# Chunks 2 and 3 of the last layer normalised by token during the last units, and a new order of the work between the layers

**Profile.** One profiled execution on the slowest core, in us unless ns is written; L12 is line 12 of the kernel. 1 busy time (PEld: TensorE's weight loads), 2 busy tenths in 40 slices (PEclk: granted clock), 3 DMA queues, 4 the chain that ended last, 5 costly groups with the idle time before them and its releaser, 6 DMA issues.

```text
span 2027.4 us, 25169 instructions; the slowest of 8 cores (2019.1 to 2027.4 us)
## 1 busy us (share of the span) xinstructions
PE 1890.9 (93%) x8796; PEld 854.6 (42%) x8796; DVE 1020.0 (50%) x1355; ACT 207.8 (10%) x327; POOL 145.8 (7%) x234
## 2 busy tenths in 40 slices
PE   2379999999999999999899899999999999999993
PEld 0134444444444444444344344444444444444442
DVE  1333555545555545658655785233335656633255
ACT  0000000000000000010101100000001010000014
POOL 1200000000000000013111000000000000000000
PEclk9889999999999999999999899999999999999995
DMA  9998888888888888998728254354455868853419
GB/s 156 180 186 136 127 111 111 110 122 120 117 111 109 111 121 121 136 190 179 173 66 142 59 103 88 76 104 78 85 108 134 179 160 186 192 97 67 83 47 285
DMA packets 125549, 256.68 MB, mean 127 GB/s; under 512 B 18544, under 2 KB 84336, under 8 KB 113008
## 3 DMA queue, kind: packets, MB, share of 16 engines
q0 software_dynamic: 27936, 154.22, 46.2%
q1 hardware_dynamic: 65232, 67.29, 19.4%
q10 hardware_dynamic: 32256, 33.57, 5.3%
HBM read 333.71 MB, written 58.72 MB: 194 GB/s over the span
## 4 chain that ended last, share of the span: by engine, by line
PE 86%; DVE 6%; DMA 4%; issue 1%; ACT 1%; ACTq 1%; POOL 0%; DVEq 0%; SPq 0%; POOLq 0%
PE pm L465 83%; DMA X<-xk 2%; DVE X L619 2%; DVE tmp L615 2%; DMA wt<-w 1%; ACT X L815 1%; PE pm L441 1%; PE ph L406 1%; DMA wt<-wb 1%; DVE stg L573 1%; ACTq L819 1%; DMA ovB<-X 1%; DVE bs L531 0%; PE pstB L392 0%; PE pstA L390 0%
## 5 line engine op out<-in xcount | busy, mean ns | idle before, releaser
L465 PE MATMUL pm<-X,wt 128*128 128x512 bf16 x8192 | 1809.8, 381 | 81.8 <-DVE wt L546 46.9
L465 PEld LDWEIGHTS pm<-X,wt 128*128 128x128 bf16 x8192 | 803.8, 98 | 1067.0 <-issue 115.6
L569 DVE SCALAR_TENSOR_TENSOR stg<-pm,bat,ovB 128x512 bf16<-128x512 f32 x128 | 96.1, 751 | 403.4 <-PE pm L465 352.7
L796 ACT ACTIVATE sq<-stg 128x512 f32<-128x512 bf16 x192 | 121.0, 630 | 1271.5 <-DVE stg L569 886.6
L592 DVE TENSOR_TENSOR S<-S,sq 128x512 f32<-128x512 f32 x230 | 159.2, 692 | 22.6 <-issue 3.1
L531 DVE TENSOR_REDUCE bs<-ovA 128x2 f32<-128x2048 bf16 x64 | 143.5, 2278 | 14.7 <-DMA ovA<-mask 14.7
L573 DVE SCALAR_TENSOR_TENSOR stg<-pm,bft,X 128x512 bf16<-128x512 f32 x64 | 48.0, 750 | 186.9 <-PE pm L441 178.9
L573 DVE SCALAR_TENSOR_TENSOR X<-pm,bft,X 128x512 bf16<-128x512 f32 x64 | 48.1, 751 | 185.0 <-PE pm L441 184.1
L584 DVE TENSOR_TENSOR S<-S,stg 128x512 f32<-128x512 f32 x168 | 116.4, 693 | 29.4 <-DVE stg L569 19.4
L256 POOL DMA_DIRECT2D wt<-wb x64 | 34.1, 532 | 808.7 <-PE pm L441 779.0
L245 POOL DMA_DIRECT2D ovA<-mask x64 | 34.0, 531 | 717.1 <-DVE bs L531 716.3
(11 more groups left out here) (67 smaller groups left out, 281.0 us busy)
## 6 DMA issues: line engine op xcount, KB each, us to landing
wt<-wb POOLq DMA_DIRECT2D x64, 1056.0 KB, 9.2
ovA<-mask POOLq DMA_DIRECT2D x64, 512.0 KB, 8.0
wt<-w POOLq DMA_DIRECT2D x32, 1024.0 KB, 15.1
X<-xk POOLq DMA_DIRECT2D x32, 512.0 KB, 39.5
ovB<-X SPq DMA_DIRECT2D x512, 32.0 KB, 7.4
rdr<-stg ACTq DMA_DIRECT2D x128, 128.0 KB, 8.4
X<-rdr SPq DMA_DIRECT2D x32, 512.0 KB, 9.9
out<-ovA SPq DMA_DIRECT2D x64, 256.0 KB, 6.4
```

Source lines behind the costliest of these rows:

```text
L465: mm = t.matmul(bank[:, :], w[:, kt * 128:(kt + 1) * 128], xt(tc, kt), start=(kt == 0), stop=(ph == 0 and kt == KT - 1))
L569: v.scalar_tensor_tensor(dst, bank[:, :], bat[:, n:n + 1], xres[i % NXR], ALU.add, ALU.add).then_inc(s_evict, 1)
L796: sc.activation(sq[i % NSQ][:, :], src, AF.Square).then_inc(s_sq, 1)
```

**Starting point.**

- median of 3 runs: 2030.08 us (2028.75 to 2379.0)
- the profiled execution: time 2028.95 us, span 2027.4 us
- spans of the 8 cores: 2019.1 to 2027.4 us
- mean granted TensorE clock: 0.971 to 0.978 of full
- PE busy: 1890.9 us (93%)
- DVE (VectorE) busy: 1020.0 us (50%)
- ACT (ScalarE) busy: 207.8 us (10%)
- DMA: 256.68 MB, mean 127 GB/s

**Task.**

```python
def _layernorm(x, eps=1e-5):
    m = jnp.mean(x, axis=-1, keepdims=True)
    v = jnp.var(x, axis=-1, keepdims=True)
    return (x - m) / jnp.sqrt(v + eps)

# x: (4, 4096, 4096) f32, tokens by features
w = weight * (mask block of 32x32 has any 1)          # 4096 x 4096
x = _layernorm(x + x @ w.T + bias_a)                  # layer 1
logits = x @ Wr.T                                     # 8 experts
p, i = top_k(softmax(logits), 2); p = p / sum(p)      # scattered to (T, 8): wts
h = einsum('ti,eri->ter', x, A)                       # rank 16
lora = einsum('ter,te,eor->to', h, wts, Bm) * 2.0
x = _layernorm(x + x @ Wb.T + bias + lora)            # layer 2
```

**Patch.** Last layer: the last four tiles of chunk 3 are done in two halves of 256 tokens (units 253 to 256 and 257 to 260). Chunk 2 gets no feature-wise finish any more: its sums by token and its 32 turned groups are put between the matmuls of units 254 to 260, through the banks ph, pstA and pstB. All 64 groups of chunks 2 and 3 are finished in one pass each, even ones by ScalarE and odd ones by VectorE, and SyncE issues their stores. Chunk 3's moments come in two parts, one for each half of its tokens. Groups 32 to 63 are turned after unit 260, over seven banks.

Between the layers: the moments of chunk 1 are taken in unit 125 instead of 126 and those of chunk 3 in unit 148 instead of 146. Chunk 0's pieces follow units 118 to 124, with three at the first and the last. Chunk 1's pieces 0 to 7 follow units 125 to 128, pieces 8 to 11 are put between the steps of chunk 0's routing, and 12 to 15 follow units 129 and 130. GpSimd looks for due weight loads ahead of its sums and not behind them.

```diff
--- before.py
+++ after.py
     u += [(1, n, tc) for tc in (0, 1) for n in range(GRP)]
     u += [(1, n, tc) for n in range(GRP, KT) for tc in (0, 1)]
     u += [(2, n, tc) for n in range(KT - GRP) for tc in (2, 3)]
-    u += [(2, n, tc) for tc in (2, 3) for n in range(KT - GRP, KT)]
+    u += [(2, n, tc) for tc in (2, 3, 3) for n in range(KT - GRP, KT)]
     return u
...
-STATS_AT = (117, 126, 137, 146, 195, 212, 253)
+STATS_AT = (117, 125, 137, 148, 195, 212)
...
 NORM_AT = {}
 for _p in range(16):
-    NORM_AT.setdefault(118 + _p // 2, []).append((0, _p))
+    NORM_AT.setdefault((118, 118, 118, 119, 119, 120, 120, 121, 121, 122, 122,
+                        123, 123, 124, 124, 124)[_p], []).append((0, _p))
     NORM_AT.setdefault(138 + _p // 2, []).append((2, _p))
-    NORM_AT.setdefault(147 + _p // 2, []).append((3, _p))
-for _p in range(6):
-    NORM_AT.setdefault(126 + _p // 2, []).append((1, _p))
-for _p in range(9, 16):
-    NORM_AT.setdefault(129 + (_p - 9) // 2, []).append((1, _p))
+    NORM_AT.setdefault(149 + _p // 2, []).append((3, _p))
+for _p in range(8):
+    NORM_AT.setdefault(125 + _p // 2, []).append((1, _p))
+for _p in range(12, 16):
+    NORM_AT.setdefault(129 + (_p - 12) // 2, []).append((1, _p))
...
+HALF = TW // 2
+FIRST_HALF = range(252, 256)
+SECOND_HALF = range(256, 260)
+def span(i):
+    if i in FIRST_HALF:
+        return slice(0, HALF)
+    if i in SECOND_HALF:
+        return slice(HALF, TW)
+    return slice(0, TW)
+PARTS = ((0, 4), (4, 6), (6, 8))
+GROUPS = 64
+PART_AT = {254: (0, 0), 257: (24, 1)}
+TURN_AT = {254: ((16, 0), (24, 1), (31, 2))}
+for _u in range(255, 261):
+    _g = 3 + 5 * (_u - 255)
+    TURN_AT[_u] = tuple((3 + 6 * _k, _g + _k) for _k in range(5) if _g + _k < 32)
...
-    out = nc.dram_tensor("out", [NTC - 1, KT, 128, TW], F32,
+    out = nc.dram_tensor("out", [2, KT, 128, TW], F32,
                          kind="ExternalOutput").ap()
-    outt = nc.dram_tensor("outt", [4, 128, D], F32, kind="ExternalOutput").ap()
+    outt = nc.dram_tensor("outt", [8, 128, D], F32, kind="ExternalOutput").ap()
...
-        def fstage(tc, k):
+        def fstage(g):
+            tc, k = (2, 2, 0, 3)[g // 16], g % 16
             o = (tc * KT + 2 * k) * TW
             return X[:, o:o + 2 * TW].bitcast(F32)
...
-        tbank = [ph_] + pm
+        tside = [ph_, pstA, pstB]
+        tall = tside + pm
+        def tbank(g):
+            return tside[g % 3] if g < 32 else tall[(g - 32) % 7]
...
             done = 0
             for no in POOL_SUMS:
-                sums(no)
-                while LAST_OF_TILE[KT + done - NW] <= no:
+                while LAST_OF_TILE[KT + done - NW] < no:
                     load_w(1, done)
                     done += 1
+                sums(no)
             for i in range(done, 2 * KT):
                 load_w(1 + i // KT, i % KT)
...
-            for n in range(KT):
-                sy.wait_ge(s_fin, 64 + n + 1)
-                sy.dma_start(out[2, n, :, :], fstage(2, n % 16)
-                             ).then_inc(s_o2[n % 16], 16)
             for s in s_out:
                 sy.wait_ge(s, 16 * 64 // NO)
-            for s in s_o2:
-                sy.wait_ge(s, 32)
+            for g in range(GROUPS):
+                sy.wait_ge((s_fa, s_fv)[g % 2], g // 2 + 1)
+                b, q_ = g // 8, g % 8
+                sy.dma_start(outt[b, :, q_ * TW:(q_ + 1) * TW], fstage(g)
+                             ).then_inc(s_ot[g % 16], 16)
+            for s in s_ot:
+                sy.wait_ge(s, 16 * GROUPS // 16)
...
+            def part_sums(j):
+                last = (252, 256, 260)[j]
+                t.wait_ge(s_s1, last)
+                t.wait_ge(s_s2, last)
+                lo, hi = PARTS[j]
+                for b in range(lo, hi):
+                    o = 2 * TW + b * 128
+                    t.matmul(plog[:, b:b + 1], S1[:, o:o + 128], onesf[:, 0:1],
+                             start=True, stop=True)
+                    mm = t.matmul(plog[:, 8 + b:9 + b], S2[:, o:o + 128],
+                                  onesf[:, 0:1], start=True, stop=True)
+                mm.then_inc(s_st, 1)
+            def turn(g):
+                b, q_ = g // 8, g % 8
+                if g < 3:
+                    if g == 0:
+                        t.wait_ge(s_fin, 64)
+                        t.wait_ge(s_evict, 252)
+                    last = None
+                elif g < 32:
+                    last = g - 3
+                elif g < 35:
+                    last = (30, 31, 29)[g - 32]
+                elif g < 39:
+                    t.wait_ge(s_evict, 257 + g - 35)
+                    last = None
+                else:
+                    last = g - 7
+                if g == 32:
+                    t.wait_ge(s_evict, 256)
+                if g == 48:
+                    t.wait_ge(s_evict, 260)
+                if last is not None:
+                    t.wait_ge((s_fa, s_fv)[last % 2], last // 2 + 1)
+                o = (b % 4) * 128
+                for j in range(4):
+                    mm = t.matmul(tbank(g)[:, j * 128:(j + 1) * 128],
+                                  xt(b // 4, 4 * q_ + j)[:, o:o + 128],
+                                  ident[:, :], start=True, stop=True)
+                mm.then_inc(s_tr, 1)
...
                     if kt == 16 and i + 1 in STATS_AT:
                         k = STATS_AT.index(i + 1)
                         stats(k, k % 4)
+                    if i + 1 in PART_AT and kt == PART_AT[i + 1][0]:
+                        part_sums(PART_AT[i + 1][1])
+                    for at_kt, g in TURN_AT.get(i + 1, ()):
+                        if kt == at_kt:
+                            turn(g)
...
+            for g in range(32, 37):
+                turn(g)
+            part_sums(2)
+            for g in range(37, GROUPS):
+                turn(g)
...
+            def part_moments(j):
+                lo, hi = PARTS[j]
+                v.wait_ge(s_st, 7 + j)
+                step(v.tensor_scalar(mt[:, lo:hi], plog[:, lo:hi], 1.0 / D,
+                                     None, ALU.mult))
+                step(v.tensor_tensor(nmt[:, lo:hi], mt[:, lo:hi], mt[:, lo:hi],
                                      ALU.mult))
-                step(v.tensor_tensor(nmt[:, :], mt[:, :], mt[:, :], ALU.mult))
-                step(v.scalar_tensor_tensor(vt[:, :], plog[:, 4:8], 1.0 / D,
-                                            nmt[:, :], ALU.mult,
+                step(v.scalar_tensor_tensor(vt[:, lo:hi], plog[:, 8 + lo:8 + hi],
+                                            1.0 / D, nmt[:, lo:hi], ALU.mult,
                                             ALU.subtract))
-                v.tensor_scalar(vt[:, :], vt[:, :], 0.0, EPS,
+                v.tensor_scalar(vt[:, lo:hi], vt[:, lo:hi], 0.0, EPS,
                                 ALU.max, ALU.add).then_inc(s_var, 1)
-                v.wait_ge(s_rstd, 8)
-                v.scalar_tensor_tensor(nmt[:, :], mt[:, :], -1.0, rt[:, :],
-                                       ALU.mult, ALU.mult).then_inc(s_nmt, 1)
+                v.wait_ge(s_rstd, 7 + j)
+                v.scalar_tensor_tensor(nmt[:, lo:hi], mt[:, lo:hi], -1.0,
+                                       rt[:, lo:hi], ALU.mult, ALU.mult
+                                       ).then_inc(s_nmt, 1)
+            def finish(g):
+                b = g // 8
+                v.wait_ge(s_nmt, 1 if b < 4 else 2 if b < 6 else 3)
+                v.wait_ge(s_tr, g + 1)
+                if 16 <= g < 32:
+                    v.wait_ge(s_ot[g % 16], 16)
+                v.tensor_scalar(fstage(g), tbank(g)[:, :], rt[:, b:b + 1],
+                                nmt[:, b:b + 1], ALU.mult, ALU.add
+                                ).then_inc(s_fv, 1)
...
                 if ph == 1 and n == 0 and tc == 0:
-                    for p in (6, 7, 8):
-                        normalise(1, p)
+                    normalise(1, 8)
                     copy_logits(0)
+                    normalise(1, 9)
                     route(0)
+                    normalise(1, 10)
                     weigh(0)
+                    normalise(1, 11)
...
                     final(fin)
                     final(fin + 1)
                     fin += 2
-                if 253 <= no <= 255:
-                    for _ in range(3):
-                        final(fin)
-                        fin += 1
-            final(fin)
-            fin += 1
-            moments_by_token()
-            while fin < 96:
-                final(fin)
-                fin += 1
+                if no == 253:
+                    part_moments(0)
+                if no == 258:
+                    part_moments(1)
+                for g in {254: (1, 3), 255: (5, 7, 9), 256: (11, 13),
+                          257: (15, 17, 19), 258: (21, 23), 259: (25, 27),
+                          260: (29, 31, 33)}.get(no, ()):
+                    finish(g)
+            part_moments(2)
```

(118 more changed lines are left out.)

**After the run.** The kernel now needs 0.8% less time.

The changed kernel takes 2013.65 us (median of 4 runs, 2013.61 to 2013.9) against 2030.42 us for the kernel before, measured beside it: a ratio of 0.992, with a 95% interval of 0.9901 to 0.994. It is about 16 us faster. The total falls inside the range; the two parts of the sum do not fall where the prediction put them.

What follows compares the result with a forecast made beforehand. TensorE was taken to bound the middle, and what follows the last unit the end, where the store queue would set the new end. Gains of 13 us at the end and 6 us between the layers gave 2011 us, range 2001 to 2021.

Steps and rivals of the forecast that it cites:

- 6 us between the layers: Between the layers: net gain of 6 us from TensorE waiting less for VectorE, with slightly less lost to a reduced clock.
- 13 us at the end: After the last unit: 29 us instead of 53.5, less 11 us for a later last unit, gains 13 us.
- The waits on the routing: Between the layers: TensorE's waits of 3.2 and 3.0 us for VectorE go, by pieces spread around the routing.
- the wait for chunk 1's moments: Between the layers: the 2.7 us wait moves to unit 125 and grows to 4 to 5 us, behind three 2.5 us pieces.
- Chunk 3's moments: Between the layers: TensorE's wait for these moments, called similar to the one of 2.7 us, goes; no size of its own.
- The clock behind a wait: Between the layers: slightly less time lost to a reduced clock, counted with the net 6 us; no size of its own.
- The work added to TensorE: Last units: 32 turned groups cost 11 us, sums and narrower matmuls add 2, removed moments give back 2.
- the strongest way to the slower side: End: TensorE waits on three banks for engines also evicting half units, and stores go slower; end near 2036 us.
- The stores behind the last unit: After the last unit: 1 us before, 8.4 MB at some 340 GB/s in 25 us, 2 to 3 us landing; about 29 us.

**Why the prediction was right in the total and wrong in its parts.**

The main cause of the 16 us is the new order between the layers, not the new end. With that order alone the kernel is 1.02% faster than before (ratio 0.9898, about 21 us); with the new end alone it is 0.33% slower (ratio 1.0033, about 7 us). The two predicted parts, 6 us between the layers and 13 us at the end, add up to nearly the measured sum only because one was too small and the other had the wrong sign. The total was right by luck.

**The waits on the routing.** The prediction read 3.2 and 3.0 us there and said that pieces spread around the routing would remove them. They are gone in the trace after. It said that the wait for chunk 1's moments would grow from 2.7 to between 4 and 5 us, since three pieces stand behind unit 124's eviction; it is 5.4 us. Those steps were right, the last a little small. A wait of 2.2 us for weights went too; whether GpSimd's order of loads did that was not tried by itself, and in the profile of the kernel before core 0 does not show this wait.

**Chunk 3's moments.** This step failed. The prediction took this wait for one "similar" to the 2.7 us, without a row, because its list of waits ended at 1120 us; its net of 6 us leaves 1 to 2 us for it. It was 9.6 us, from 1145.7 to 1155.3 us. From unit 138 on VectorE has an eviction, two sums and two pieces for each unit, a period of 7.88 us, while TensorE takes 7.12 us for a unit. The chain of waits before shows the evictions of units 144 and 145, and the moments behind the last piece (core 1):

```profile
1139.75 0.76 DVE stg L573
...
1147.63 0.76 DVE stg L573
...
1155.27 2.04 PE pstA L390 x2
```

VectorE falls 0.76 us back with each unit. TensorE ends unit 145 at 1142.0 us and comes to the moments half a unit later, at 1145.7. By then VectorE has not begun to evict unit 145: it does so at 1147.63, 5.62 us after that unit's end, and the moments can start 7.64 us later, behind the eviction, the sums and the last two pieces. The wait is the sum less the half unit: 5.62 + 7.64 - 3.66 = 9.60 us. Taken two units later, the moments give VectorE 14 us more, and no wait of TensorE is left there in the kernel after. With these moments put back in unit 146 (and chunk 3's pieces behind them from unit 147) the changed kernel loses 13 us by ratio (0.9985 against 0.992), and 12.0 us in the trace. This one shift is the larger half of what the change gains between the layers.

**The clock behind a wait.** The prediction expected "slightly less" to be lost here. The granted clock is lower behind the long waits: the stretch of 20 us with the 9.6 us has 0.77, and the pair of matmuls for the moments right behind it takes 2.04 us, where it takes 1.02 us when TensorE has been busy (unit 117, the level of 2.4 GHz). From 940 to 1180 us the share of clock below full, times busy time, adds up to about 9 us before and 3 us after, an estimate from the clocks of the stretches of 20 us. With 15.3 us less waiting (20.7 to 5.4) that makes 21 of the 22.1 us that the stage from unit 117 to 252 became shorter.

**The work added to TensorE.** Predicted: 11 us for the 32 groups, 2 us for sums and half units, 2 us back, so the last unit 11 us later. The work itself was cheaper. Four turning matmuls take 0.22 us in line, not 0.35, so about 7 us for all. The half units are nearly free: 256 columns take 0.11 us where 512 take 0.22. The sums by token take about 2.5 us. Together with eight half units of 3.6 us that is 39 us, and 54.6 were used.

**The waits for banks.** This step failed too. Of the missing 16 us, 13.4 are waits for a bank, one in each of units 255 to 260, and the lower clock behind the longest of them (3.7 us) costs about 1.6 more. They are what the prediction named as the strongest way to the slower side, and did not put into its sum: TensorE, turning through three banks, waits for engines that also evict half units. But the engines were not too slow. VectorE was busy 5.0 of 10 us there and ScalarE 2.3 (1950 to 1960 us). The finishes stood behind the eviction in their programs, and the eviction waits for the end of the unit, so the three banks could not come free before that end. With only the order changed, so that a unit's groups are finished ahead of its eviction, units 253 to 260 take 40.2 us and the kernel 1998.11 us. The end is then 74.4 us from unit 252 against 84.1 before, 10 us shorter where 13 were predicted; with the order of the change it is 5 us longer. PSUM — Partial Sum Buffer of the Trainium skill, section "Engine vs sequencer instructions", says that the queues of ScalarE and VectorE are strictly first in, first out. The trace after agrees (core 0): VectorE's finish of a group whose bank was full at 1935.2 us began at 1939.18, behind the eviction and the sums of the unit, although VectorE had been idle for 3.25 us ahead of that eviction.

**The stores behind the last unit.** Predicted 29 us, measured 34.7. That stores and not the finishing engines set the end is right: from 2000 us on no engine computes, while the DMA engines still move 245 GB/s to 2010 us. Two terms were too small. The queue was not full 1 us after the last unit ended, but about 5 us after (share 0.43 in 1970 to 1980 us, 0.97 in 1980 to 1990), since chunk 3's first groups are turned only then; that is 4 of the 5.7 us. And from 1980 us 33 groups of 0.262 MB take 29.7 us, which is 291 GB/s with the last landing in it; at the predicted 340 GB/s with 2 to 3 us for the landing they would take 28. The Trainium skill's page DMA: Bandwidth & Descriptors, section "Bandwidth", gives each of two cores that stream at once in one memory domain about 358 GB/s. The two stretches of 10 us with a full share, 295 and 329 GB/s, stay below that; a shorter one of the kernel before, 2000 to 2005 us, has 369.

What stays open: the cause of the weight wait, what of the rest of the gain between the layers each of the other moves brings, and whether the end gains more from turning chunk 3's first half before its last unit. None was tried by itself.

**What to carry to other kernels.**

Work put between the matmuls of another stage is paid by its order on the engines that empty its banks: put the read that frees a bank ahead of anything that waits for the current unit to end, or TensorE stops once for each unit. When a list of waits backs a sum, let it cover the whole stage. Compare an engine's period for each unit with TensorE's: VectorE fell 0.76 us behind in each unit, and that backlog, with the last unit's own work behind it, was a wait of 9.6 us. Taking its result two units later removed the wait.

**What the runs showed of the hardware.**

Turning matmuls (128x128 against 128 columns, bf16) between others take 55 ns each at the full clock, although each has a weight load of 98 ns on record (1930 to 1950 us of the kernel with the finishes in front): the loads run beside the matmuls even when these are that short. Matmuls of 256 columns run at 110 ns each, half of the 216 ns of those of 512.

The 128 turning matmuls in line did not lower the granted clock. In the kernel with the finishes in front TensorE has no idle time in these two stretches (core 1):

```profile
1930.00:1940.00 10.00, 10.00 (x116) 9.22 (x114) 6.48 (x12) 4.80 (x9) 0.00 (x0) 1.00 0.60 201
1940.00:1950.00 10.00, 10.00 (x115) 9.29 (x113) 6.14 (x12) 4.61 (x7) 0.00 (x0) 1.00 0.93 264
```

In the changed kernel the clock falls after the longest of the waits for banks, 3.7 us, the one that holds chunk 3's first moments (core 1):

```profile
1960.00:1970.00 10.00, 6.54 (x53) 5.33 (x53) 3.42 (x9) 3.46 (x7) 0.00 (x0) 0.83 0.39 134
```

Shorter waits had either outcome. Behind a wait of 2.2 us that ended at 1939.4 us in the changed kernel six matmuls and a turn went on at the full clock (0.88 us). Behind one of 2.2 us that ended at 1960.0 us in the kernel with the new end alone the same work took 1.66 us, about the level of 1.2 GHz.
